# Cross-attention scan with a mixture of experts: rolled loops and another order in the routed-expert stage

## The diff under test

In the routed stage the programs of ScalarE, TensorE and VectorE get a loop of four blocks a turn in place of most of the unrolled blocks; block numbers, the waits' counts and the column of `row_w` are then worked out from the loop's register. ScalarE's step becomes weight_head(j+2), turn_tokens(j+2), hidden_gate(j), turn_hidden(j). VectorE's token_rest in step j is that of block j+1 instead of j+2, and `add_bias` reads its expert from memory again and waits for the earlier store apart. GpSimd's wait for the block's rows comes ahead of the waits for earlier stores. In the shared stage a few items change places: the split in two of the second batch's `turn_normed` and `token_rests` is given up, and one `weight_rests` comes ahead of `rstd_first(1)`.

```diff
@@ gpsimd: weight_rests order and the scatter's wait
-            for c in range(2, 5):
+            for c in range(2, 6):
                 weight_rests(c)
             rstd_first(1)
-            weight_rests(5)
...
+                pool.wait_ge(s["y_ready"], j + 1)
                 if j >= 2:
                     pool.wait_ge(s["y_odd" if j % 2 else "y_even"], 16 * (j // 2))
...
                     wait_apart(pool, s["y_even" if j % 2 else "y_odd"], landed)
-                pool.wait_ge(s["y_ready"], j + 1)
@@ scalar, shared-expert stage
             gelu(3)
-            turn_normed(1, range(2))
             hidden_heads(2)
-            turn_normed(1, range(2, LT))
+            turn_normed(1)
             hidden_heads(3)
@@ scalar, routed-expert stage
             def step(j, round_, r):
 
-                if j + 2 < NBLK:
+                if not isinstance(j, int) or j + 2 < NBLK:
+                    weight_head(j + 2, (r + 2) % RING, round_ + (r + 2) // RING)
                     turn_tokens(j + 2, r % 2)
                 hidden_gate(j, r % 2)
-                if j >= 1:
-                    turn_hidden(j - 1, (r - 1) % 2)
-                if j + 2 < NBLK:
-                    weight_head(j + 2, (r + 2) % RING, round_ + (r + 2) // RING)
+                turn_hidden(j, r % 2)
...
             for j in range(RING):
                 step(j, 0, j)
-            for j in range(RING, (NBLK - 2) // RING * RING):
-                step(j, j // RING, j % RING)
+            with act.Fori(1, (NBLK - 2) // RING) as jj:
+                for r in range(RING):
+                    step(RING * jj + r, jj, r)
             for j in range((NBLK - 2) // RING * RING, NBLK):
                 step(j, j // RING, j % RING)
-            turn_hidden(NBLK - 1, (NBLK - 1) % 2)
@@ vector, shared-expert stage
             hidden_shared(3)
-            token_rests(1, range(2))
             hidden_rests(2)
-            token_rests(1, range(2, LT))
+            token_rests(1)
             hidden_rests(3)
@@ vector, routed-expert stage
-            experts = {}
-
             def hidden_bias(j, half):
-                e = experts[j] = expert_of(j)
+                e = expert_of(j)
...
             def add_bias(j, r, round_):
 
-                e = experts[j]
-                if j >= RING:
-                    dve.wait_ge(s["y_odd" if r % 2 else "y_even"], 16 * (RING // 2 * round_ + r // 2 - 1))
+                e = expert_of(j)
+                if not isinstance(j, int) or j >= RING:
+                    wait_apart(dve, s["y_odd" if r % 2 else "y_even"], 16 * (RING // 2 * round_ + r // 2 - 1))
                 dve.wait_ge(s["o_ready"], j + 1)
...
             def step(j, round_, r):
+                if isinstance(j, int) and j == 1:
+                    token_rest(2, 0)
                 hidden_bias(j, r % 2)
-                if j + 2 < NBLK:
-                    token_rest(j + 2, r % 2)
+                if not isinstance(j, int) or 1 < j < NBLK - 1:
+                    token_rest(j + 1, (r + 1) % 2)
                 hidden(j, r % 2)
...
-            for j in range(2 * RING, (NBLK - 2) // RING * RING):
-                step(j, j // RING, j % RING)
+            with dve.Fori(2, (NBLK - 2) // RING) as jj:
+                for r in range(RING):
+                    step(RING * jj + r, jj, r)
@@ tensor, routed-expert stage
-            for j in range(RING, (NBLK - 2) // RING * RING):
-                step(j, j // RING, j % RING)
+            with pe.Fori(1, (NBLK - 2) // RING) as jj:
+                for r in range(RING):
+                    step(RING * jj + r, jj, r)
```

More of the change, by code:

```diff
@@ L812, in gates, with turn_normed @@
                                    scale=rstd[:, ec:ec + 1]).then_inc(s["gate_ready"], 1)
-            def turn_normed(b, places=range(LT)):
-                for i in places:
-                    lt = TILES[b][i]
+            def turn_normed(b):
+                for i, lt in enumerate(TILES[b]):
                     act.wait_ge(s["xnt_ready"], b * LT + i + 1)
@@ L1124, in normed, with token_rests @@
                                       ALU.subtract, ALU.mult).then_inc(s["xn_ready"], 1)
-            def token_rests(b, places=range(LT)):
-                for i in places:
-                    lt = TILES[b][i]
+            def token_rests(b):
+                for i, lt in enumerate(TILES[b]):
                     dve.wait_ge(s["xnt_copied"], b * LT + i + 1)
@@ L1401, in hidden @@
                 dve.wait_ge(s["hb_ready"], j + 1)
-                dve.scalar_tensor_tensor(out=hy[:, half], in0=hg[:, half], scalar=row_w[:, j:j + 1], in1=hb[:, half, F:2 * F],
+                dve.scalar_tensor_tensor(out=hy[:, half], in0=hg[:, half], scalar=row_w[:, ds(j, 1)], in1=hb[:, half, F:2 * F],
                                          op0=ALU.mult, op1=ALU.mult).then_inc(s["hy_ready"], 1)
             def add_bias(j, r, round_):
-                e = experts[j]
-                if j >= RING:
-                    dve.wait_ge(s["y_odd" if r % 2 else "y_even"], 16 * (RING // 2 * round_ + r // 2 - 1))
+                e = expert_of(j)
+                if not isinstance(j, int) or j >= RING:
+                    wait_apart(dve, s["y_odd" if r % 2 else "y_even"], 16 * (RING // 2 * round_ + r // 2 - 1))
                 dve.wait_ge(s["o_ready"], j + 1)
-                dve.scalar_tensor_tensor(out=y_sb[r], in0=tile(b2_all, e), scalar=row_w[:, j:j + 1], in1=ps[:, 6 + r % 2],
+                dve.scalar_tensor_tensor(out=y_sb[r], in0=tile(b2_all, e), scalar=row_w[:, ds(j, 1)], in1=ps[:, 6 + r % 2],
                                          op0=ALU.mult, op1=ALU.add).then_inc(s["y_ready"], 1)
             def step(j, round_, r):
+                if isinstance(j, int) and j == 1:
+                    token_rest(2, 0)
                 hidden_bias(j, r % 2)
-                if j + 2 < NBLK:
-                    token_rest(j + 2, r % 2)
+                if not isinstance(j, int) or 1 < j < NBLK - 1:
+                    token_rest(j + 1, (r + 1) % 2)
                 hidden(j, r % 2)
-                if j >= 4:
+                if not isinstance(j, int) or j >= 4:
                     add_bias(j - 2, (r - 2) % RING, round_ + (r - 2) // RING)
-                if j == 3:
+                if isinstance(j, int) and j == 3:
                     dve.wait_ge(s["loaded_b2"], 16 * 2)
@@ L1810, in down @@
                 pe.wait_ge(s[f"down_{r}"], 16 * (round_ + 1))
-                if j == 0:
+                if isinstance(j, int) and j == 0:
                     pe.wait_ge(s["so_added"], NT)
@@ L1822, in step @@
                 turn_hidden(j, r)
-                if j + 3 < NBLK:
+                if not isinstance(j, int) or j + 3 < NBLK:
                     turn_tokens(j + 3, (r + 3) % RING, round_ + (r + 3) // RING)
-                if j >= 1:
+                if not isinstance(j, int) or j >= 1:
                     down(j - 1, (r - 1) % RING, round_ + (r - 1) // RING)
```

## The program it belongs to

```python
# x: (4, 512, 512), ctx: (4, 512, 256); 16 routed experts, top 2; 2 shared experts
def reference(x, ctx_1024, ...):
    x = x + selective_scan(ctx_1024, z=layernorm(x), ...)     # 512 channels, 16 states, gated with silu(z)
    n = layernorm(x)
    aff = sigmoid(einsum('bsd,de->bse', n, wa))
    topk_p, topk_i = top_k(aff, 2)
    combine = sum(one_hot(topk_i, 16) * (topk_p / sum(topk_p))[..., None], axis=2)
    # expert: (gelu(n @ g + gb) * (n @ w1 + b1)) @ w2 + b2, with g, w1: 512 x 256 and w2: 256 x 512
    routed = einsum('bsed,bse->bsd', experts_all(n, rg, rgb, rw1, rb1, rw2, rb2), combine)
    shared = sum(experts_all(n, sg, sgb, sw1, sb1, sw2, sb2), axis=2)
    return n + shared + routed
```

## The kernel as it stood

| what | value |
| --- | --- |
| measured time, median of 3 | 869.89 us |
| the profiled execution: its own time, its span | 870.78 us, 869.0 us |
| busy over the span: TensorE, VectorE, ScalarE, GpSimd | 781.0, 674.5, 521.2, 559.7 us |
| TensorE busy in 640 to 760 us, 760 to 800, 800 to 840, 840 to 869 | 120.00, 39.34, 37.80, 13.43 us |
| VectorE, ScalarE busy in 680 to 720 us | 25.74, 16.77 us |
| DMA share in 640 to 680 us, 680 to 720, 720 to 760, 760 to 800 | 0.82, 0.83, 0.82, 0.73 |
| VectorE, mean of one: hidden_bias L1396, token_rest L1386, hidden L1402, add_bias L1411, weight_rest L1381 | 690, 424, 486, 747, 1226 ns |
| ScalarE, mean of one: turn_tokens L903 and L904, hidden_gate L915, turn_hidden L920, weight_head L911 | 372 and 377, 426, 370, 1055 ns |
| ScalarE idle before weight_head L911 with the weights' DMA as releaser | 25.5 us in all |

### One profiled run, no edit

How to read it: one execution, slowest core, us unless ns; L and a number is a source line. 1 busy time by engine, 2 the same in 40 slices (tenths; PEclk the granted TensorE clock), 3 DMA queues, 4 the chain that set the end, 5 groups by cost and what they waited for, 6 DMA issues and landing times.

```text
span 869.0 us, 15375 instructions
## 1 busy us (share of the span) xinstructions
PE 781.0 (90%) x4384; PEld 590.0 (68%) x4384; DVE 674.5 (78%) x859; ACT 521.2 (60%) x883; POOL 559.7 (64%) x348
## 2 busy tenths in 40 slices
PE   6963699999999988999899999999999999999992
PEld 3622688888888878888778778886555555555551
DVE  4999999989998998999787668735666666666561
ACT  3897799999999999996342522032433444343330
POOL 9552299989999999999845551132446555555332
PEclk9976799999999999999999999999999999999997
DMA  6010321112141213200320112248478887877764
GB/s 185 1 54 2 97 62 53 59 49 63 54 153 51 62 42 106 61 26 19 128 97 1 49 49 97 86 159 324 78 183 209 218 223 181 216 166 177 199 144 48
DMA packets 35399, 91.83 MB, mean 106 GB/s; under 512 B 8716, under 2 KB 9228, under 8 KB 32000
## 3 DMA queue, kind: packets, MB, share of 16 engines
q1 hardware_dynamic: 23360, 65.50, 22.2%
q0 software_dynamic: 11968, 25.44, 15.1%
HBM read 122.24 MB, written 21.36 MB: 165 GB/s over the span
## 4 chain that ended last, share of the span: by engine, by line
PE 39%; DVE 19%; SPq 16%; issue 10%; POOL 7%; ACT 6%; DMA 3%; DVEq 0%; POOLq 0%; ACTq 0%
DVE r L1056 12%; PE ps L1560 6%; POOL r L527 5%; PE ps L1457 5%; PE ps L1459 5%; PE ps L1583 5%; PE ps L1458 5%; SPq L390 4%; SPq L391 4%; SPq L392 4%; SPq L393 3%; PE ps L1561 3%; PE ps L1796 2%; PE ps L1815 1%; DVE r L959 1%
## 5 line engine op out<-in xcount | busy, mean ns | idle before, releaser
L527 POOL TENSOR_TENSOR r<-r,mem 128x1024 f32<-128x1024 f32 x127 | 297.5, 2383 | 34.3 <-DVE r L1056 34.1
L1056 DVE TENSOR_TENSOR_SCAN r<-r,ps 128x1024 f32<-128x1024 f32 x128 | 286.1, 2275 | 9.0 <-issue 8.5
L753 ACT ACTIVATE r<-mem,nega 128x511 f32<-128x511 f32 x256 | 166.5, 713 | 1.1 <-DVE r L1056 1.0
L1560 PE MATMUL ps<-ident,mem 128*128 128x128 f32 x768 | 130.5, 279 | 27.6 <-DVE r L1056 21.2
L1583 PE MATMUL ps<-ident,r 128*128 128x128 f32 x1024 | 132.6, 273 | 3.8 <-DVE r L1086 2.4
L768 ACT ACTIVATE mem<-mem,b_turned 128x512 f32<-128x512 f32 x192 | 124.7, 714 | 8.9 <-PE ps L1561 8.6
L1560 PEld LDWEIGHTS ps<-ident,mem 128*128 128x128 f32 x768 | 87.3, 142 | 52.7 <-issue 51.6
L1583 PEld LDWEIGHTS ps<-ident,r 128*128 128x128 f32 x1024 | 115.9, 141 | 4.4 <-DVE r L1086 2.6
L1561 PE MATMUL ps<-mem 128*128 128x128 f32 x512 | 100.0, 277 | 0.0
L1457 PE MATMUL ps<-split 128*128 128x512 f32 x216 | 87.3, 404 | 3.4 <-issue 1.1
L903 ACT CAST blk_val_again<-ps 128x256 fp32r<-128x256 f32 x47 | 17.5, 372 | 120.8 <-PE ps L1782 111.8
(11 more groups left out here) (206 smaller groups left out, 1267.3 us busy)
## 6 DMA issues: line engine op xcount, KB each, us to landing
r<-in_r_up SPq DMA_DIRECT2D x47, 1024.0 KB
mem<-in_r_down SPq DMA_DIRECT2D x47, 512.0 KB
mem<-cm_rows SPq DMA_DIRECT2D x64, 256.0 KB, 3.3
mem<-in_r_b SPq DMA_DIRECT2D x4, 2048.0 KB, 9.7
out<-acc POOLq DMA_DIRECT2D x17, 256.0 KB, 2.9
r<-in_x SPq DMA_DIRECT2D x4, 1024.0 KB, 5.0
xn_scratch<-r SPq DMA_DIRECT2D x16, 256.0 KB, 2.8
mem<-in_ctx_t SPq DMA_DIRECT2D x4, 512.0 KB, 7.3
```

The source lines that it names most:

```text
L527: pool.tensor_tensor(state[:, k % 2, ec:ec + 2], state[:, k % 2, ec:ec + 2], c, ALU.mult).then_inc(s["weighed"], 1)
L753: act.activation(decay[:, k % 2, ec, 1:L], delta[:, b, ec, 1:L], ACT.Exp, scale=nega[:, ec, n:n + 1]).then_inc(s["decay_ready"], 1)
L1056: dve.tensor_tensor_scan(state[:, half, ec:ec + 2].rearrange("p e l -> p (e l)"), decay[:, half, ec:ec + 2].rearrange("p e l -> p (e l)"), ...
L1560: pe.transpose(ps[:, ec, lt * P:(lt + 1) * P], dbu_t[:, k % 2, lt, ec * P:(ec + 1) * P], ident[:])
```

## Timing with the edit

Slower: a run takes 1.0% more time than it did.

The changed kernel takes 879.19 us (median of 4 runs, 876.62 to 882.0) against 870.34 us for the kernel before on the same chip: a ratio of 1.0100 with a 95% interval of 1.0074 to 1.0128, so 8.9 us slower. The forecast was 890 us (873 to 912): the side was right, the size was more than double.

The account below looks back on a forecast made before the run. The prediction took TensorE, at 5.49 us a block, to bound the routed stage. It added 10 us for late weights and 10 us for register work to 870 us, giving 890 us, with a range of 873 to 912 us.

Parts of the forecast that it names:

- what bounds the stage: Routed stage: TensorE sets the pace, busy for all of 640 to 760 us at 5.49 us a block, with next to nothing to win.
- the mechanism of the orders: ScalarE's routed step: weight_head ahead of turn_tokens and hidden_gate lets a late weight load hold up the current block's gelu.
- The price of one such load: Routed block with hidden_gate at 757.63: VectorE's product at 764.05 instead of about 761.7, a TensorE stall of 2.3 us.
- the slack of the new order: Routed stage: ScalarE's and VectorE's chain from turn_hidden to the next up has only about 0.5 us to spare.
- 10 us of the 25.5 us of late weights on the path: Routed stage: of the 25.5 us that weight_head waits, 10 us were put on the path under the new order.
- 10 us of register work at 0.25 us a block: Routed stage's loops: counts from registers, mostly hidden behind running instructions, were to cost 0.25 us a block over 40 blocks, 10 us.
- The two 10 us terms: Routed stage: 10 us for weight_head's late weights and 10 us for the loops' register work, both added to 870 us.
- the shared stage and GpSimd counted as nothing: Shared stage and GpSimd: the changes there were counted as costing nothing.

## Review

### Why the prediction was wrong in size and right in side

The prediction was 890 us, 20 us more than before; measured were 879.19 us against 870.34 us, 8.9 us more (ratio 1.0100, 1.0074 to 1.0128).

**The main cause.** The routed stage lost the slack between TensorE and its two helpers, ScalarE and VectorE. VectorE's `token_rest`, the last piece that TensorE's `up` needs, was ready 5.51 us ahead of it in the kernel before; the new orders of work leave 0.62 us, and the register work on top of them leaves none (0.10 us, at once). So late weights and register work now reach TensorE: 22 of its 46 steps take more than 5.55 us, where three did. From the first to the last turn of the 47 blocks' hidden rows the changed kernel takes 257.30 us against 251.02 us, 6.3 of the 8.7 us between the two profiled spans; the rest is in the shared stage and at the end. In whole times, ScalarE's and VectorE's new order of work, put alone into the kernel before, costs 0.57% (0.41 to 0.73%), and the loops with their register work and the second read of the expert, alone, 0.60% (0.37 to 0.82%). Put back one at a time from the changed kernel, the old orders leave 0.53% of its 1.00%, the unrolled programs 0.62%. For the orders the traces show how they cost; for the loops alone they do not, as the slack is whole in that kernel.

**Right: what bounds the stage.** TensorE's block of 5.49 us was taken as the pace with nothing to win. With the sync engine's loop unrolled the kernel before kept 5.49 us in all steps but one (and the shorter ones at both ends). But it is only half of it, and a sign was missed: the sync engine issued its up loads 5.77 us apart in the kernel before and never waited from 640 to 850 us, so it fell behind TensorE, and late weights lengthened three of the last steps. That unrolling won 2.9 us (0.9960, 0.9942 to 0.9978).

**Right: the mechanism of the orders.** It was said that weight_head ahead of turn_tokens and the gelu lets late weights hold up the block under way. With the orders alone in the kernel before, a wait of 3.64 us for weights held up the gelu, left TensorE idle for 1.31 us at once and made two steps 1.98 us longer in sum; the kernel before took a wait of 3.01 us for the same load without any loss. The price of one such load was near as well: 2.3 us were forecast for this block. So was the slack of the new order, put at about 0.5 us: `token_rest` ends 0.62 us before `up`, and 0.10 us of that is the handing over.

**Wrong: 10 us of the 25.5 us of late weights on the path.** This is the first mis-sized term. The orders alone lengthened the first-to-last stretch by 254.48 - 251.02 = 3.5 us, and the kernel by 5.4 us (871.90 against 866.49). The 10 us were a share, given without a working, of the lateness of the kernel before. Lateness is no constant: each time TensorE is held up, the sync engine, which hardly ever waits itself, gains on it, and the next weights are less late. The sync engine's last up load is issued 237.2 us after the first turn_hidden in the kernel before and 237.6 us after it in the changed one, but the last turn_hidden comes 13.8 us behind that load before and 19.7 us after the change. ScalarE's wait for weights in 640 to 850 us fell from 25.5 us to 16.9 us with the orders alone and to 7.1 us under the whole change. And the kernel before had already paid part of it: its own long steps of 6.38, 7.43 and 6.22 us are 3.6 us over 5.49 us.

**Wrong: 10 us of register work at 0.25 us a block.** This is the second mis-sized term, and its form was wrong as well. It was thought of as a toll on each block. With the loops alone, TensorE's steps stay at 5.49 us, at the turns of the loops too, except after late weights, and `token_rest` stays 5.51 us ahead: the register work hides as long as the old orders leave slack. Only with the new orders, which leave 0.5 us, does it come out as a toll: with the sync engine's loop unrolled, so that no weights are late, the changed kernel takes 252.15 us for the stretch where the kernel before with the same edit takes 248.44 us, 3.7 us in 46 steps or 0.08 us a block, in stalls of 0.1 to 0.6 us. (The one long step of that kernel before, 6.56 us, came from rows that GpSimd's gather brought late; without it the toll is 4.8 us.) The orders alone don't show these stalls: there every step from the second to the 24th is 5.49 us. The two 10 us terms together measured 6.3 us in the trace.

**The register reads.** The sync engine's reads start at 714.52, 715.17 and 715.81 us in the changed kernel's chain, 0.65 us apart, three to a load. The page of the Trainium skill "DMA: Bandwidth & Descriptors", section "Latency and other measured facts", puts the floor of a `tensor_load` at about 600 ns, and this trace agrees. At the turns of the loops nothing is lost: with the loops alone, TensorE's steps there are 5.49 to 5.50 us like the others. The page of the Trainium skill "Runtime: NRT & Kernel Launch", section "Instruction fetch mechanics", says that a taken branch to code outside the fetched window stalls the engine until the code is there. No run here shows such a stall on TensorE.

**Wrong: the shared stage and GpSimd counted as nothing.** They are 1.5 and 1.2 us of the 8.7 us between the profiled spans. Giving up the split of the second batch's turn_normed and token_rests (with weight_rests moved ahead) lengthened the stretch from the end of the scan to the router's sigmoid from 110.0 or 110.1 to 111.6 or 111.7 us, in each of eleven traces according to whether the kernel had it; its time alone was 1.0016 of before (0.9999 to 1.0033), so it is shown by the traces and not by the times. GpSimd's wait for the rows, moved ahead of a register read, starts the scatter of the last block but two 1.37 us after the rows instead of 0.28 us, and the end hangs on it: 20.89 us instead of 19.70 us from the last turn. All six kernels with this change show the 1.37 us, all five without it the 0.28 us. Its time alone, 1.0007 (0.9986 to 1.0028), can't tell it from zero.

**What stays open.** Whether both parts cost only through late weights was put to the test and is not so: with late weights gone from both kernels, the difference was 9.8 us, of which the two traces have 3.7 us in the routed stage. What the loops cost alone is open. Of their 5.9 us the one trace shows 4.1 us, all in three steps after late weights. The slack is not smaller there; the loads took longer from their issue to their use (7.1, 7.0 and 9.7 us against 5.7, 6.6 and 7.0 us), and 1.7 us are TensorE's clock, which was granted at half its speed for 3 us behind one idle time. Whether the loops cause this or the one execution had it by chance was not found; the loops with the shared-stage and GpSimd's changes, in the old orders, cost 0.53% (0.29 to 0.78%), less than the loops alone, though the intervals overlap. Nor do the times tell whether the parts overlap: alone they sum to 1.40%, together they cost 1.00% (0.74 to 1.28%). One execution in which a load lands late differs by some us from the next: with GpSimd's change alone a single step took 8.99 us. And which of ScalarE's and VectorE's orders weighs more isn't settled: with ScalarE's put back the ratio was 1.0076 (1.0047 to 1.0105).

### What to carry to other kernels

Look at the engine that issues the loads, even if its DMA rows are 0.1 us long: if it never waits and its issues come further apart (5.77 us) than the bound engine's steps (5.49 us), it falls behind and sets the pace in the end, and unrolling its loop is a gain (here 0.4%). Before an order is changed or a program rolled up, measure how long each input is ready before its use: against 5.51 us of slack the loops' register work left every step at 5.49 us, against 0.5 us it became stalls. Price a lost slack over the whole stretch and not load by load, since a held-up consumer gives the producer time to catch up, and subtract what the kernel before already pays. Keep register reads ahead of the wait that comes last, not behind it: 1.1 us at the end of this kernel is one such read.

### What the runs showed of the hardware that was not expected

- Register work of a rolled loop costs nothing that the trace shows on an engine with slack: with three engines' programs rolled, TensorE's steps stayed at 5.49 us to 0.1 us wherever weights were not late. At each turn of the loops `token_rest` lost 0.08 us of its 5.51 us of slack.
- One idle time of 2.67 us was followed by 3 us at a granted clock of 0.50 (1.2 of 2.4 GHz), in which four matmuls took 3.26 us instead of 1.88 us; in another kernel an idle time of 2.76 us was not.
- The same 1 MB load took 5.0 to 9.7 us from its issue to the instruction that waited for it, in the eleven traces.
- An issuing engine's register reads start 0.65 us apart, three to a load, and a load took 2.4 us where nothing held it up; an up and a down load with the loop's turn came to 5.77 us a block on average, above TensorE's 5.49 us, although a DMA row itself is 0.08 to 0.36 us long.
- Stretches of a single core repeat very closely even where whole times scatter by 5 us: the 110 us from the end of the scan to the sigmoid were 110.0 or 110.1 us in all five kernels that left it alone, and 111.6 or 111.7 us in the six that changed it.
